# Attention stage of a fused decoder layer: four blocks summed before one pass of ones, input and weight transposes taken off TensorE

**Trace summary.** The page is one execution under the profiler, slowest core; times in us unless marked ns, Lnnn a source line. Parts: engine busy times, 40 slices in busy tenths (PEclk is TensorE's granted clock), DMA queues, the critical chain, the costliest instruction groups (busy, mean ns, idle before and its releaser), DMA issues. The chain is left out here.

```text
span 6936.4 us, 104541 instructions
## 1 busy us (share of the span) xinstructions
PE 6660.1 (96%) x34660; PEld 3037.5 (44%) x34660; DVE 5333.8 (77%) x7167; ACT 2873.1 (41%) x3779; POOL 3511.7 (51%) x1882
## 2 busy tenths in 40 slices
PE   6999999999999999999979999999999999999899
PEld 4334443344433444334434444444444444444344
DVE  4677556675566755677579999999999999999788
ACT  2443334433344333443344444444444444444211
POOL 0554334543355433554457666666766666676100
PEclk9999999999999999999989999999999999999999
DMA  3101111011110111101122222222222222222577
GB/s 115 51 23 48 60 60 51 23 48 60 60 51 23 48 60 60 51 23 48 48 66 81 79 73 82 83 83 79 81 79 75 79 83 83 79 81 71 142 184 174
DMA packets 276431, 493.67 MB, mean 71 GB/s; under 512 B 96400, under 2 KB 191120, under 8 KB 275920
## 3 DMA queue, kind: packets, MB, share of 16 engines
q1 hardware_dynamic: 275920, 486.79, 23.4%
HBM read 305.30 MB, written 147.29 MB: 65 GB/s over the span
## 5 line engine op out<-in xcount | busy, mean ns | idle before, releaser
L327 POOL TENSOR_TENSOR a_base<-a_base,a_probs 128x1024 f32<-128x1024 f32 x512 | 1203.4, 2382 | 695.4 <-ACT a_probs L589 695.4
L1018 POOL TENSOR_TENSOR c_z<-c_z 128x1024 f32<-128x1024 f32 (+1 forms) x512 | 1096.6, 2142 | 845.3 <-DVE c_z L1293 825.1
L667 DVE TENSOR_REDUCE a_max<-a_ps 128x1 f32<-128x512 f32 x2048 | 1317.5, 683 | 175.0 <-PE a_ps L388 172.1
L1081 PE MATMUL c_y<-c_u_hi,c_toe 128*128 128x512 f16 x3584 | 1359.6, 379 | 6.7 <-DVE c_z L1293 4.7
L1082 PE MATMUL c_y<-c_u_lo,c_toe 128*128 128x512 f16 x3584 | 1359.3, 379 | 0.0
L1083 PE MATMUL c_y<-c_u_hi,c_toe 128*128 128x512 f16 x3584 | 1359.1, 379 | 0.0
L589 ACT ACTIVATE a_probs<-a_score 128x1024 f32<-128x1024 f32 x768 | 784.9, 1024 | 516.2 <-PE a_score L468 480.1
L1293 DVE TENSOR_TENSOR c_z<-c_y,c_cT 128x512 f32<-128x512 f32 x1024 | 678.9, 681 | 178.0 <-PE c_y L1083 172.6
L388 PE MATMUL a_ps<-a_ks,a_qs 96*128 96x512 f16 x2048 | 727.8, 387 | 77.6 <-DVE a_max L667 70.5
L1172 ACT ACTIVATE c_u_hi<-c_u 128x1024 f16<-128x1024 f32 x512 | 539.9, 1055 | 599.2 <-DVE c_u L1267 589.8
L1285 DVE TENSOR_TENSOR c_u_lo<-c_u,c_u_hi 128x1024 f16<-128x1024 f32 x512 | 760.4, 1495 | 3.0 <-ACT c_u_hi L1172 3.0
(11 more groups left out here) (149 smaller groups left out, 10427.2 us busy)
## 6 DMA issues: line engine op xcount, KB each, us to landing
c_toe<-toeplitz_halves SPq DMA_DIRECT2D x64, 704.0 KB, 5.7
a_xin<-in_x SPq DMA_DIRECT2D x16, 2048.0 KB, 7.8
a_xres<-in_x SPq DMA_DIRECT2D x16, 2048.0 KB, 8.2
a_qs<-a_qk_hi SPq DMA_DIRECT2D x512, 64.0 KB, 2.0
x_rows<-a_xres SPq DMA_DIRECT2D x16, 2048.0 KB, 6.8
c_xr<-x_rows SPq DMA_DIRECT2D x64, 512.0 KB, 7.3
c_cT<-in_ctx_T SPq DMA_DIRECT2D x64, 512.0 KB, 3.7
c_cr<-in_ctx SPq DMA_DIRECT2D x64, 512.0 KB, 5.1
```

The source lines that it names most:

```text
L327: nc.gpsimd.tensor_tensor(base[:, g % 2, heads, :], base[:, g % 2, heads, :], block_of(g, t)[:, heads, :], ALU.add).then_inc(added, 1)
L667: nc.vector.reduce_max(maxima[:, g % 2, chunk, c:c + 1], bank[:, :], AX_X).then_inc(freed, 1)
L1018: nc.gpsimd.tensor_tensor(zz[:, :, 0:width], zz[:, :, 0:width], zz[:, :, width:2 * width], ALU.add).then_inc(tree_step, 1)
L1081: nc.tensor.matmul(out[:, :], w_hi, hi[:, cols], start=first, stop=False, skip_group_check=True)
```

**Old kernel.**

| | before |
|---|---|
| time, median of 3 runs (lowest, highest) | 6946.67 us (6938.26, 6955.93) |
| the profiled execution: time, span | 6938.26 us, 6936.4 us |
| busy: TensorE, VectorE, ScalarE, GpSimd | 6660.1, 5333.8, 2873.1, 3511.7 us |
| mean granted TensorE clock | 0.986 |

**Computes.**

```python
x = x + _L0_attn_ref(_layernorm(x, axis=-1), Wq, Wk, Wv, memory, memory_norm, memory_weight)
x = x + _L0_xattn_ref(_layernorm(x, axis=-1), k, fside_S2_0, ctx_2048, ctx_2048, 8)
x = x + _L0_ffn_ref(_layernorm(x, axis=-1), weight, weight_scale, bias)

def _L0_attn_ref(x, Wq, Wk, Wv, memory, memory_norm, memory_weight):
    # 4 query groups x 8 heads of 32 columns; keys and values are shared by the query groups
    q, k, v = x @ Wq.T, x @ Wk.T, x @ Wv.T
    probs = softmax(q k^T / sqrt(32))            # per batch, query group and head: 512 x 512
    a_dot = probs @ v
    sigma_q = elu(q)
    a_mem = sigma_q @ memory / (sigma_q @ memory_norm)
    w = sigmoid(memory_weight)
    return a_dot * (1 - w) + a_mem * w
```

**Modification.**

- The pass of ones runs once per group, over `base` alone, at step 2 of the next group. Six additions of 128x1024 per group come before it: GpSimd makes five, VectorE the sixth (`add_last`).
- The addition of the mixed result to `xres` moves from GpSimd to VectorE, into `attn_mix`; the scaling by `mixw` there moves into the copy of v.
- The input is split into halves before it is transposed, and the halves are transposed by DMA, issued in group 7. The weights come already transposed from the host, in six chunks of 256 columns that are split while the first projections run.
- The preparation of the convolution's filter moves into the attention stage (GpSimd), and the copies of the first Toeplitz blocks move to the last batch.

```diff
+SUM_AT = 2
+ADDS = 5
+XN_AT = {(5, 2): 0, (6, 0): 1, (6, 2): 2, (7, 0): 3}
+W_CHUNK = 2 * P
+CHUNKS = [4, 0, 1, 2, 3, 5]
...
+            W_rows = W_T.rearrange("(k p) e -> p k e", p=P)
+
+            def load_rows(b):
+                for st in range(NS):
+                    sp.dma_start(xin[:, st, :], x[b, st * P:(st + 1) * P, :]).then_inc(xin_in[st], 16)
+
+            def turn(n, halves, st):
+
+                for part, half in enumerate((xT_hi, xT_lo)):
+                    sp.wait_ge((xn_hi_done, xn_lo_done)[part], n * NS + st + 1)
+                    sp.dma_start_transpose(half[:, :, st * P:(st + 1) * P], halves[:, part, :]).then_inc(xT_in, 16)
+
+            load_rows(0)
+            sp.dma_start(ident[:, :], ident_in).then_inc(const_in, 16)
...
+            for n in range(len(CHUNKS)):
+                sp.dma_start(w_raw(n), W_rows[:, :, w_columns(n)]).then_inc(w_in[n], 16)
...
-                    sp.wait_ge(filled, b * FILLS + ND - (FILLS - AT["xt"]) if has_prev else ND)
-                    sp.dma_start(xin[:, :, :], x[b + 1].rearrange("(t p) d -> p t d", p=P)).then_inc(xin_in, 16)
+                    sp.wait_ge(xn_lo_done, NS * (b + 1))
+                    load_rows(b + 1)
...
+                    if g == 7 and has_next:
+                        sp.wait_ge(pr_filled, (b + 1) * 12)
+                        turn(b + 1, xs, 0)
+                        turn(b + 1, xs, 1)
+                    sp.wait_ge(freed, b * FILLS + AT["rows", g])
                     sp.dma_start(qs[3 * DH:3 * DH + 1, 4 * g:4 * g + 4, :], mrow[:, g % 2, :]).then_inc(ms_in[g % 2], 16)
...
+                    if g == 7 and has_next:
+                        turn(b + 1, xs, 2)
+                        turn(b + 1, xs, 3)
+                    if not has_next and 2 <= g < 2 + TOE_AHEAD:
+                        copy_toeplitz(sp, k_pad, toeplitz, toe_done, g - 2)
...
-            def add_mixed(g, banks):
-
-
-                pool.wait_ge(freed, banks)
-                part = xres[:, :, g * P:(g + 1) * P]
-                nc.gpsimd.tensor_tensor(part, part, mixed[:, :].rearrange("p (s e) -> p s e", s=NS), ALU.add).then_inc(x1_done, 1)
...
-                    for t in (1, 2):
-                        for pair in range(2):
-                            n = 4 * g + 2 * t - 2 + pair
+                    for t in (1, 2, 3):
+                        for pair in range(2 if t < 3 else 1):
+                            n = ADDS * g + 2 * t - 2 + pair
                             pool.wait_ge(exp_done, b * 64 + 2 * (4 * g + t) + pair + 1)
                             if t == 1:
                                 pool.wait_ge(av_tick, b * 32 + 4 * g + 1)
                             else:
-                                pool.wait_ge(added, b * 32 + n - 1)
+                                pool.wait_ge(added, b * NG * ADDS + n - 1)
                             heads = slice(2 * pair, 2 * pair + 2)
                             nc.gpsimd.tensor_tensor(base[:, g % 2, heads, :], base[:, g % 2, heads, :], block_of(g, t)[:, heads, :],
                                                     ALU.add).then_inc(added, 1)
...
-            for n in range(N_W):
-                pe.wait_ge(w_in[n % 4], 16 * (n // 4 + 1))
-                for c in range(2):
-                    wait(pe, w_done, 2 * n + c - 1)
-                    for k in range(4):
-                        m = nc.tensor.transpose(misc[c][:, k * P:(k + 1) * P], xres[:, n % 4, (4 * c + k) * P:(4 * c + k + 1) * P], ident[:, :])
-                    m.then_inc(w_filled, 1)
-            pe.wait_ge(w_done, 2 * N_W)
...
-            def xn_transposes(f, kk):
-                bank = fill(f)
-                for st in range(NS):
-                    m = nc.tensor.transpose(bank[:, st * P:(st + 1) * P], xin[:, st, kk * P:(kk + 1) * P], ident[:, :])
-                m.then_inc(filled, 1)
...
+                pe.wait_ge(xT_in, 32 * NS * (b + 1))
...
+                def summed(n, slot, f):
+
+                    bank = fill(f)
+                    pe.wait_ge(added, ADDS * (n + 1))
+                    pe.wait_ge(added_last, n + 1)
+                    for j in range(4):
+                        m = nc.tensor.matmul(bank[DH * j:DH * j + DH, :], ones[:, :], base[:, slot, j, :], start=True, stop=True)
+                    m.then_inc(filled, 1)
...
+                    if not has_prev and at % 2 == 0:
+                        pe.wait_ge(w_done, at // 2 + 1)
...
-                        out_transposes(b * NG - 1, b * FILLS + ND - TAIL, Count(b * FILLS + ND - TAIL, ND - TAIL), 1 + SKIP)
+                        summed(b * NG - 1, 1, Count(b * FILLS - TAIL, -TAIL))
+                    if stage == "k1" and has_prev:
+                        out_transposes(b * NG - 1, b * FILLS - TAIL + 1, Count(b * FILLS - TAIL + 1, 1 - TAIL), 1 + SKIP)
...
-                def summed(g):
-
-                    bank = fill(f)
-                    for src, first in ((block_of(g, 3), True), (base[:, g % 2, :, :], False)):
-                        if not first:
-                            pe.wait_ge(added, b * 32 + 4 * g + 4)
-                        for j in range(4):
-                            m = nc.tensor.matmul(bank[DH * j:DH * j + DH, :], ones[:, :], src[:, j, :], start=first, stop=not first)
-                    m.then_inc(filled, 1)
...
-                        if has_next and (g, t) in XT_AT:
-                            kk = XT_AT[g, t]
-                            if kk == 0:
-                                pe.wait_ge(norm_done, (b + 2) * NS)
-                            xn_transposes(f, kk)
-                        if t == 0 and g > 0:
-                            summed(g - 1)
+                        if t == SUM_AT and g > 0:
+                            summed(b * NG + g - 1, (g - 1) % 2, f)
...
+            def weights_hi(n):
+                act.wait_ge(w_in[n], 16)
+                nc.scalar.activation(w_hi[:, :, w_columns(n)], w_raw(n), ACT.Copy, scale=W_S).then_inc(w_hi_done, 1)
+
+            def xn_hi(n, halves, st):
+
+                act.wait_ge(norm_done, n * NS + st + 1)
+                if halves is xs:
+                    act.wait_ge(xT_in, 32 * (n * NS + st))
+                nc.scalar.activation(halves[:, 0, :], xin[:, st, :], ACT.Copy, scale=XN_S).then_inc(xn_hi_done, 1)
+
+            for st in range(NS):
+                xn_hi(0, first_halves(st), st)
+            weights_hi(0)
+            weights_hi(1)
...
+                            act.wait_ge(av_tick, b * 32 + 4 * (back // 3) + back % 3 + 2)
                             if back % 3 == 2:
-                                act.wait_ge(filled, sum_end if g > 0 else b * FILLS + ND - TAIL)
+                                act.wait_ge(added, ADDS * (b * NG + back // 3 + 1))
...
-                        if has_next and (g, t) in XT_AT:
-                            n = f.next()
-                            xn_hi(n, (ND + f.n - 1) % 3, XT_AT[g, t])
-                        if t == 0 and g > 0:
+                        if has_next and (g, t) in XN_AT:
+                            xn_hi(b + 1, xs, XN_AT[g, t])
...
+            def weights_lo(n):
                 dve.wait_ge(w_hi_done, n + 1)
-                rows = (slice(None), slice(4 * (n % 2), 4 * (n % 2) + 4), slice((n // 2) * P, (n // 2 + 1) * P))
-                nc.vector.scalar_tensor_tensor(out=w_lo[rows], in0=misc[n % 2][:, :].rearrange("p (k e) -> p k e", k=4), scalar=W_S,
-                                               in1=w_hi[rows], op0=ALU.mult, op1=ALU.subtract).then_inc(w_done, 1)
...
-            def xn_lo(n_fill, n_hi, slot, kk):
-                dve.wait_ge(hi_done, n_hi + 1)
-                nc.vector.scalar_tensor_tensor(out=xT_lo[:, kk, :], in0=misc[slot][:, :], scalar=XN_S, in1=xT_hi[:, kk, :],
-                                               op0=ALU.mult, op1=ALU.subtract).then_inc(freed, 1)
+            def xn_lo(n, halves, st):
+                dve.wait_ge(xn_hi_done, n * NS + st + 1)
+                nc.vector.scalar_tensor_tensor(out=halves[:, 1, :], in0=xin[:, st, :], scalar=XN_S, in1=halves[:, 0, :],
+                                               op0=ALU.mult, op1=ALU.subtract).then_inc(xn_lo_done, 1)
...
                 def attn_mix(g, n, f, step=1):
 
                     bank = bank_ready(f)
-                    nc.vector.reciprocal(rsum[:, 0, :], bank[:, 0:4 * NS]).then_inc(freed, 1)
+                    nc.vector.reciprocal(rsum[:, :], bank[:, 0:4 * NS]).then_inc(freed, 1)
                     dve.wait_ge(freed, f.now())
-                    nc.vector.tensor_scalar(rsum[:, 1, :], rsum[:, 0, :], mixw[:, 4:5], None, ALU.mult).then_inc(quot_step, 1)
-                    dve.wait_ge(quot_step, n + 1)
                     bank = bank_ready(f)
                     wait(dve, x1_done, n)
-                    nc.vector.tensor_tensor(mixed[:, :].rearrange("p (h d) -> p h d", d=DH), bank[:, :].rearrange("p (h d) -> p h d", d=DH),
```

(193 more changed lines are left out.)

78 lines of the change are left out of this document (20 added, 58 removed).

**Effect.** New time over old: 1.024, so slower.

The change made the kernel slower: 7115.82 us (7108.61 to 7119.98, 4 runs) against 6946.39 us beside it, a ratio of 1.024 with a 95% interval of 1.0224 to 1.0257. The forecast was 6870 us, 6780 to 6960.

What follows compares the result with a forecast made beforehand. TensorE was taken to set the pace of most attention stretches, VectorE close behind. Keeping 2.5 us per batch (40 us) plus 35 at the start gave 75 us less: 6870 us, range 6780 to 6960.

Steps and rivals of the forecast that it cites:

- the start: Before the first projections, at 75.88 us: without weight transposes and with x loaded at once, an estimated 35 us less.
- the eight fills of input transposes: Input transposes leaving TensorE: eight fills of 0.53 us, 4.2 us per batch, 68 us in all.
- only the scaling of 16 columns: Attention stage: the one piece of work VectorE gives up, 657 ns on the mean, against two additions it gets.
- groups 6 and 7 keep 2 us each: Late attention groups, VectorE busy only 5.72 us: each keeps about 2 us of what TensorE saves.
- The ceiling of 113 us from one pass of ones: Attention sums: dropping one of two passes on TensorE, 0.88 us each, saves at most 7.0 us per batch.
- VectorE's growth: Attention groups: sixth addition about 2.2 us, residual addition 1.1; about 2.6 us more per group, groups 1 to 5 passing to VectorE.
- strongest way to a slower kernel: Groups 1 to 5: sixth addition waits for two GpSimd additions, VectorE grows 4.5 us each; near 7030 us; slower overall: 0.11.

**Why the forecast failed.**

**The main cause.** The kernel became 169 us slower, for the most part because two new pieces of work collide on VectorE. The change puts two new duties on VectorE in the same steps of groups 5 to 7 — the sixth addition of the softmax sums and the low half of the next batch's input — and orders the low half first. The low half waits for ScalarE; the addition and the copy of the sums, for which ScalarE and TensorE wait, stand behind it. Group 6 went from 13.7 to 18.5 us. Each duty alone is bearable: with the last group's output made early in every case, both together took 7041 us, the sums alone 6951, the input split alone 6933, and the kernel before about 6940. Together they cost 90 to 108 us more than one of them. A kernel with the new start and neither was not run; if it takes 6905 us (an estimate: 6940 less the 35 us of the start), the sums and the split together cost 136 us: 46 come with the sums alone, 28 with the split alone, and 62 only because the two meet. Moving the low half behind the sums, with nothing else changed, took 56 us off and brought group 6 to 13.2 us.

**The second cause, which the forecast did not have at all.** The change makes the last group's output one projection stage later. The store of the batch waits for the output, the stacking of keys and queries queues behind the store, and TensorE waited for stacked queries 49.3 us in 14 batches, 3.5 us in each. With the output one stage earlier alone the kernel took 7041 us, 75 less, and the projections fell from 91.9 to 87.1 us (86.3 before).

**The step that failed: the eight fills of input transposes, 4.2 us per batch, were booked as a gain, with no price for what takes their place.** The forecast let VectorE give up "only the scaling of 16 columns" and gave the new form of the input's halves nothing. The low half went from eight 128x512 operations of 0.69 us to four of 128x1024 at 1.83 us, which is 7.3 us per batch of VectorE for 5.5, and each comes behind ScalarE's high half. With the old transposes put back on TensorE alone the kernel took 7002 us, 114 less than the change: the work that had been taken off TensorE was cheaper there. The forecast also let groups 6 and 7 keep 2 us each because VectorE is busy less than half of group 6 in the kernel before; they grew by 4.8 and 0.3 us. What decided was not busy time but what stands first in VectorE's order.

**The start: right.** With the weight transposes gone and x loaded at once, 35 us were forecast; the first projection moved from 75.9 to 40.9 us.

**The ceiling of 113 us from one pass of ones, most of it given back by groups 1 to 5: the mechanism was right, the size too kind.** The forecast put VectorE's growth at 2.6 us per group. By the means of the sixth addition, the residual addition and the scaling it measured 2.05 + 1.02 - 0.66 = 2.4. It left out that instructions which the change does not touch would be slowed: normalising the next input, four operations in group 4, went from 1.28 to 1.72 us each, 1.7 us per batch. It took 1.71 us with the sums alone, where GpSimd makes five additions, and 1.33 us with the input split alone, where it makes four. And groups 1 to 5 did not only give back TensorE's saving. With the sums alone they grew from 83.8 to 87.6 us, mostly in groups 3 and 4, where VectorE was already near its limit (17.27 of 18.00 us busy in a group 3 before): 17.6 to 18.9 and 18.7 to 21.2 us. Groups 6 and 7 fell by 1.3 us together; 4 had been forecast.

**The forecast's strongest way to a slower kernel,** a sixth addition that waits for GpSimd in each of groups 1 to 5 (7030 us), had the right wait and the wrong place. In groups 2 to 5 the addition took 1.21 to 1.23 us, no wait at all, and 1.90 us in group 1. It took 3.2 and 3.4 us in groups 6 and 7, and 3.4 us behind the last exponential. In the group 6 that was looked at it had started late, 0.10 us after GpSimd began to add for the next group; with the low half moved behind it, it took 1.21 us there.

**What stays open.** How the 11.4 us of the groups divide exactly is not shown. Lower clock and waits come together in group 6 (mean granted clock 0.86), and no run separated them. The addition to the residual stayed on VectorE in every run, so its own part is not known either, and no run had both the new order and the early output.

**What to carry to other kernels.**

When work moves from the engine that sets the pace to one that "has room", look at the order of instructions on the receiver: who waits for what stands behind the new work, and what the new work itself waits for. Price the replacement as well as what is removed. And follow a result that is produced one stage later down its queue: the store that waits for it delays every transfer issued behind it.

**What the runs showed of the hardware.**

A VectorE addition of two SBUF operands of 128x1024 float32 takes 1.21 us alone and up to 3.39 us when GpSimd, whose additions take 2.36 us (median), has just begun one; the low half of the input, with two SBUF operands too, took 1.22 to 2.54 us. The kernel before already showed such a spread: a VectorE scaling of 16 columns took between 0.23 and 2.46 us. The Trainium skill, page "SBUF — State Buffer", section "SBUF: two separate sides", says that the two engines share a pair of ports by an exclusive lock, held by whichever starts first for its whole instruction; on VectorE's side this goes for operations with two SBUF inputs or in a two-port mode. The traces agree: the extra 2.2 us are nearly one GpSimd addition.

The granted clock of TensorE fell around a short idle time: in one group 6 TensorE stood 2.58 us, and in the 3.6 us behind that wait the granted clock was 0.50, the lower of its two levels; eight products then took 1.86 us instead of 1.05. A DMA transpose of a 128x1024 float16 half cost SyncE 1.25 us to issue (median of 120, 1.23 to 2.09) and landed after 3.2 to 3.3 us (medians of the low and the high halves).
